# Layer 1's first two fronts and first maxima placed between the steps of layer 0's last batch

**Trace summary.** The page is one execution under the profiler, slowest core; times in us unless marked ns, Lnnn a source line. Parts: engine busy times, 40 slices in busy tenths (PEclk is TensorE's granted clock), DMA queues, the critical chain, the costliest instruction groups (busy, mean ns, idle before and its releaser), DMA issues.

```text
span 1810.7 us, 29502 instructions
## 1 busy us (share of the span) xinstructions
PE 1412.2 (78%) x10550; PEld 620.0 (34%) x10550; DVE 1134.3 (63%) x4007; ACT 927.8 (51%) x1711; POOL 533.4 (29%) x678
## 2 busy tenths in 40 slices
PE   4546676766653799999999999999999998998655
PEld 3334454533320233333333333333333333333212
DVE  1568686857633878767667677777677777652221
ACT  0215353545510165566666666666666666676422
POOL 3144342322446314132323232323232324101100
PEclk9665556568765699999999999999999999999766
DMA  6252212010001011111111121211121212101100
GB/s 210 39 77 29 33 24 32 3 18 1 1 0 53 26 22 41 19 43 19 38 23 39 23 38 23 39 23 39 23 39 23 39 23 39 23 10 27 17 13 6
DMA packets 61858, 56.90 MB, mean 31 GB/s; under 512 B 26051, under 2 KB 56899, under 8 KB 61144
## 3 DMA queue, kind: packets, MB, share of 16 engines
q1 hardware_dynamic: 46208, 35.10, 11.0%
q0 software_dynamic: 14400, 15.66, 4.7%
q10 hardware_dynamic: 1104, 4.26, 0.7%
HBM read 9.06 MB, written 1.05 MB: 6 GB/s over the span
## 4 chain that ended last, share of the span: by engine, by line
PE 41%; DVE 10%; issue 8%; ACT 6%; POOL 5%; DMA 3%; SPq 1%; POOLq 0%; DVEq 0%
PE PS L953 37%; PE PS L1013 4%; DMA room<-room 3%; DVE minus_max L1644 3%; ACT hidden L733 2%; POOL room L673 2%; DVE cross_minus_max L1820 1%; DVE out_normed L1624 1%; ACT probs L726 1%; DVE ctx_keys_stacked L1641 1%; ACT x_normed L714 1%; POOL x_normed L607 1%; POOL room L611 1%; ACT h_channels L714 1%; DVE stats L1612 1%
## 5 line engine op out<-in xcount | busy, mean ns | idle before, releaser
L726 ACT ACTIVATE probs<-PS 128x512 f32<-128x512 f32 x768 | 450.1, 595 | 333.3 <-PE PS L953 327.4
L1644 DVE TENSOR_REDUCE minus_max<-PS 128x1 f32<-128x512 f32 x512 | 347.3, 687 | 201.5 <-PE PS L953 199.2
L953 PE MATMUL PS<-room 128*128 128x512 bf16 (+1 forms) x776 | 286.1, 383 | 5.3 <-DVE minus_max L1644 4.0
L953 PE MATMUL PS<-probs,values 128*32 128x256 f32 (+1 forms) x4096 | 275.0, 366 | 1.2 <-ACT probs L790 1.2
L513 POOL TENSOR_TENSOR rstd<-ve,minus_half 128x4 f32<-128x4 f32 x48 | 49.3, 1027 | 762.3 <-DVE ve L1619 762.0
L1641 DVE CUSTOM_DVE_ANT_0 ctx_keys_stacked<-PS,self_bias 128x512 bf16<-128x512 f32 x256 | 172.2, 689 | 87.3 <-PE PS L953 84.7
L733 ACT ACTIVATE hidden<-PS 77x512 f32<-77x512 f32 x192 | 114.0, 594 | 78.1 <-PE PS L953 77.6
L953 PEld LDWEIGHTS PS<-probs,values 128*32 128x32 f32 (+1 forms) x4096 | 85.9, 119 | 149.5 <-issue 94.5
L953 PE MATMUL PS<-ctx_keys_stacked,room 128*128 128x154 bf16 (+1 forms) x640 | 74.2, 241 | 66.5 <-DVE cross_minus_max L1820 30.9
L953 PE MATMUL PS<-k_stacked,q_stacked 48*64 48x64 bf16 (+1 forms) x704 | 92.5, 287 | 38.8 <-issue 14.8
L953 PEld LDWEIGHTS PS<-room 128*128 128x128 bf16 (+1 forms) x776 | 78.2, 103 | 118.4 <-ACT probs L726 39.1
(11 more groups left out here) (212 smaller groups left out, 2349.6 us busy)
## 6 DMA issues: line engine op xcount, KB each, us to landing
k_stacked<-qk_parts POOLq DMA_DIRECT2D x144, 32.0 KB, 3.1
room<-qk_parts SPq DMA_DIRECT2D x144, 32.0 KB
room<-qk_parts POOLq DMA_DIRECT2D x144, 32.0 KB, 3.3
room<-room SPq DMA_DIRECT2D x72, 64.0 KB
room<-room POOLq DMA_DIRECT2D x72, 64.0 KB, 4.8
weights<-in_wpack ACTq DMA_DIRECT2D x1, 3200.0 KB
q_stacked<-qk_parts SPq DMA_DIRECT2D x48, 64.0 KB
k_stacked<-qk_parts SPq DMA_DIRECT2D x48, 64.0 KB
```

The costliest lines, as they stand in the source:

```text
L726: a_.activation(GP[:, 4 * (grp % 2) + p % 4, :], PS[:, BANK_B[p % 2], :], ACT.Exp).then_inc(S["b_exp"], 1)
L953: return t_.matmul(o, a, m, start=start, stop=stop, **kw)
L1644: v.tensor_reduce(mneg[:, t, 2 * j + i:2 * j + i + 1], PS[:, BANK_A[a % 2], :], AX.X, ALU.max, negate=True).then_inc(S["a_used"], 1)
```

**Old kernel.**

| what | value |
|---|---|
| time, median of 3 | 1813.98 us (1808.78 to 1820.41) |
| profiled execution, its span | 1812.47 us, 1810.7 us |
| busy TensorE matmul (PE) | 1412.2 us, 78% |
| busy VectorE (DVE) | 1134.3 us, 63% |
| busy ScalarE (ACT) | 927.8 us, 51% |
| busy GpSimd (POOL) | 533.4 us, 29% |
| 500 to 520 us | PE 6.27, DVE 11.06, ACT 1.73 us busy, PE clock 0.50 |
| 540 to 560 us | PE 5.27, DVE 3.23, ACT 1.55 us busy, PE clock 0.60 |
| 560 to 580 us | PE 3.85, DVE 6.39, ACT 0.00 us busy, PE clock 0.67 |
| 660 to 680 us | PE 20.00, DVE 14.94, ACT 13.04 us busy, PE clock 1.00 |

**Reference program.**

```python
# layer 0
h = _ln(x) * (1 + sc_msa) + sh_msa
qkv = jnp.roll(h @ w_qkv + b_qkv, -SHIFT, axis=1)      # windows of 64 rows
...
x = x + self_attn * g_msa                              # rolled back
top_s, top_i = jax.lax.top_k(scores, TOPK)             # cross attention, 77 keys, 16 kept
...
x = x + cross * g_mca
x = x + swiglu(_ln(x) * (1 + sc_mlp) + sh_mlp) * g_mlp
# layer 1
x_norm = _ln(x, norm1_w) * (1 + sc_msa) + sh_msa       # q, k with rotary embedding
self_out = _attn(q, k, v, attn_mask) @ attn_out_W      # 512 x 512 scores, 16 heads
x = x + g_msa * self_out
...
# layers 2 and 3: self attention, cross attention, feed-forward
```

**Change tried.** One list, `STEPS`, now gives the order of points for ScalarE, TensorE and VectorE; its steps call `layer0_step` and `main_step`, which hold the former loop bodies. The points of slot -2 that hold item 0's front follow points 26 to 41 of layer 0's slot 4 one by one. The points 12 to 63 of slot -1 (item 0's first 52 maxima, item 1's front) are spread over the first 16 points of slot 5, which hold the last batch's output and feed-forward. Rows are rolled back per batch. The stacked buffers QS2 and QZ0 change places between `room` and the weights, the front of item 1 has banks, norm buffers and a row buffer of its own, item 0's first maxima alternate other banks, and GpSimd's fills of the stacked buffers stand in slots 4 and 5.

```diff
+        STEPS = [(0, s, p) for s in range(-1, B) for p in range(POINTS0)]
+        for p in range(POINTS0):
+            STEPS.append((0, B, p))
+            if FRONT_AT <= p < FRONT_AT + 16:
+                STEPS.append((1, -2, 48 + p - FRONT_AT))
+        for p in range(LEAD):
+            STEPS.append((0, B + 1, p))
+            STEPS += [(1, -1, q) for q in range(*(A_FROM + (POINTS - A_FROM) * k // LEAD for k in (p, p + 1)))]
+        STEPS += [(1, s, p) for s in range(N + 2) for p in range(POINTS)]
...
+        def bank_a(n, a):
+            return (BANK_B if n == 0 and a < POINTS - A_FROM else BANK_A)[a % 2]
+        def front_banks(n):
+            return (BANK_V, BANK_1) if n == 1 else BANK_2
+        def front_norm(n):
+            return (XN1, st, mv, ve, rstd) if n == 1 else (XN2, st2, mv2, ve2, rstd2)
+        def rotary(n):
+            return (U[:, 0, :], U[:, 1, :]) if n < 2 else (HB[:, 0, :], HB[:, 1, :])
...
-            sp.wait_ge(S["zf_x"], B)
-            q = P - SHIFT
-            sp.dma_start(xs[SHIFT:P, :, :], xr[0:q, :, :]).then_inc(S["unrolled"], 16)
-            for b in range(B):
+            def unroll(b):
+                q = P - SHIFT
+                sp.wait_ge(S["zf_x"], b + 1)
+                if b:
+                    sp.wait_ge(S["unrolled"], 48 * b)
+                sp.dma_start(xs[SHIFT:P, T * b:T * b + T, :], xr[0:q, T * b:T * b + T, :]).then_inc(S["unrolled"], 16)
...
+            unroll(0)
             for s in SLOTS:
                 if item(s + 1)[0]:
                     queries_in(s + 1, 1)
+                if s == -1:
+                    unroll(1)
+                    unroll(2)
...
                 if item(s + 1)[0]:
                     self_rows_in(s + 1, 0)
+                if s == -1:
+                    unroll(3)
...
+                    if s == B and p == 0:
+                        pool.wait_ge(S["z_b_ready"], 4 * B)
+                        pool.wait_ge(S["t_pw"], 8 * (B - 1))
+                        zeros_and_ones(QS, 0, 0)
+                    if s == B and p == FRONT_AT + 2:
+                        deviation(S["c2_ve"], S["c2_rs"], ve2, rstd2, order2("front", 0))
+                    if s == B and p == score_point(7) + 2:
+                        pool.wait_ge(S["t_scores"], 8 * B)
+                        pool.wait_ge(S["t_pw"], 8 * B - 2)
+                        zeros_and_ones(QZ0, 1, 2)
+                    if s == B and p == POINTS0 - 1:
+                        pool.wait_ge(S["z_qk_in"], 384 * B)
+                        front_keys(0)
+                        keys_in(0, 1)
                     if s == B + 1 and p == 0:
-                        pool.wait_ge(S["z_b_ready"], 4 * B)
-                        pool.wait_ge(S["t_pw"], 8 * B)
-                        zeros_and_ones(QS, 0, 0)
-                        pool.wait_ge(S["late_consts"], 2)
+                        pool.wait_ge(S["t_pT"], 8 * B)
+                        pool.wait_ge(S["t_e"], 8 * B)
+                        zeros_and_ones(QZ1, 1, 4)
+                        g.memset(KS2, 0.0).then_inc(S["late_consts"], 1)
+                        pool.wait_ge(S["late_consts"], LATE_KEYS)
+                    if s == B + 1 and p == LEAD - 4:
+                        deviation(S["c2_ve"], S["c2_rs"], ve, rstd, order2("front", 1))
+                    if s == B + 1 and p == LEAD - 2:
+                        pool.wait_ge(S["zf_up_ps"], 4 * B)
+                        zeros_and_ones(QS2, 0, LATE_KEYS)
+                    if s == B + 1 and p == LEAD - 1:
+                        front_keys(1)
...
+            for stage, s, p in STEPS:
+                (layer0_step, main_step)[stage](s, p)
...
+FRONT_AT = 26
+LEAD = 16
 FF_AT = {4: ((0, 0), (1, 8), (2, 16)), 5: ((3, 7),)}
```

More of the change, by code:

```diff
@@ L393, in max_rows_in @@
                                  rows[24 * i:24 * i + 24, :]).then_inc(done, 16)
-            for s in SLOTS0:
+            for s in range(-1, B):
                 if s == 0:
@@ L440, in queries_in @@
                             S["late_rows"], 16)
+                    sp.wait_ge(S["late_consts"], LATE_ODD)
                 if n >= 2:
@@ L534, in zeros_and_ones, with three_parts, keys_in, front_keys @@
                     n += 1
+                pool.wait_ge(S["late_consts"], n)
+            def three_parts(src, dst, part, n):
+                g.tensor_copy(dst[:, 0, :], src).then_inc(part, 1)
+                pool.wait_ge(part, 4 * n + 1)
+                g.tensor_tensor(src, src, dst[:, 0, :], ALU.subtract).then_inc(part, 1)
+                pool.wait_ge(part, 4 * n + 2)
+                g.tensor_copy(dst[:, 1, :], src).then_inc(part, 1)
+                pool.wait_ge(part, 4 * n + 3)
+                g.tensor_tensor(dst[:, 2, :], src, dst[:, 1, :], ALU.subtract).then_inc(part, 1)
+            def keys_in(n, half):
+                if half == 0 and n == 1:
+                    pool.wait_ge(S["late_rows"], 32)
+                if n >= 2:
+                    pool.wait_ge(S["b_ready"], 64 * (n - 2) + 32 * half + 32)
+                for part in range(3):
+                    pool.wait_ge(S["f_kpart"], 4 * n + (1, 3, 4)[part])
+                    for r in range(len(KEY_PART)):
+                        if KEY_PART[r] == part:
+                            for i in range(2):
+                                pool.dma_start(KSs[n % 2][64 * i + 8 * r:64 * i + 8 * r + 8, 4 * half:4 * half + 4, :],
+                                               qkp[64 * i + 32 * half:64 * i + 32 * half + 32, 1, part, :]).then_inc(
+                                    S[("k_low", "k_high")[half]], 16)
+            def front_keys(n):
+                pool.wait_ge(S["f_k"], n + 1)
+                if n:
+                    pool.wait_ge(S["k_low"], 192 * n)
+                    pool.wait_ge(S["k_high"], 192 * n)
+                three_parts(qk[:, 1, :], qkp[:, 1, :, :], S["f_kpart"], n)
+                keys_in(n, 0)
             for s in SLOTS0:
@@ L601, in _ @@
                         g.tensor_tensor(pw, pw, E[:, u % 2, :, :], ALU.mult).then_inc(S["t_pw"], 1)
[L604 to L630, removed]
             def ctx_values_in(n):
@@ L643, in ctx_values_in @@
                 pool.wait_ge(S["xb_kv"], 2 * n + 2)
-            for s in SLOTS:
+            for s in range(N + 2):
                 n = s - 2
                 l, b = item(n)
[L648 to L651, removed]
+                if s == 0:
+                    pool.wait_ge(S["unrolled"], 48 * B)
+                    pool.wait_ge(S["t_pv"], 8 * B)
+                    pool.wait_ge(S["late_consts"], LATE_ODD)
                     g.memset(QX, 1.0).then_inc(S["late_consts"], 1)
@@ L858, in _ @@
-            for s in SLOTS:
+                if s == 0 and p == 0:
+                    act.wait_ge(S["ctx_turn"], 1)
+                    out_of(ctxLT[:, :], PS[:, PREP_ADA, 128:128 + B * NC], S["ctx_turn"])
+                    ctx_keys_out(0)
+                    ctx_keys_out(1)
+                if s == 0 and p in PREP_LATE:
+                    ctx_keys_out(2 + PREP_LATE.index(p))
+                if seq(e):
+                    if p == 0:
+                        act.wait_ge(S["t_pv"], 8 * e + 8)
+                        out_of(U0[:, :, :], PS[:, BANK_U[0]:BANK_U[1] + 1, :], S["z_u2"])
+                    if p == 3:
+                        act.wait_ge(S["z2_onT"], e + 1)
+                        out_of(H1[:, :], PS[:, BANK_T[0], :], S["z2_oT"])
+                    if p == 4:
+                        act.wait_ge(S["z2_yps"], e + 1)
+                        out_of(XN1[:, :, :].rearrange("p t c -> p (t c)"), PS[:, BANK_T[1], :], S["z2_y"],
+                               vec(0, e, 1, 3), vec(0, e, 1, 2))
@@ new lines, in layer0_step @@
+                if seq(s + 1):
+                    n = s + 1
+                    if p == Z_FRONT[3]:
+                        act.wait_ge(S["c1_xnT"], order1("front", n) + 1)
+                        out_of(HF[:, :], PS[:, BANK_Z[0], :], S["c1_h"], vec(0, n, 0, 1), vec(0, n, 0, 0))
+                    if p == Z_FRONT[4]:
+                        act.wait_ge(S["z_qk_ps"], n + 1)
+                        if n:
+                            act.wait_ge(S["z_qk_in"], 384 * n)
+                            act.wait_ge(S["z_kpart"], 4 * n)
+                        out_of(qk[:, 0, :], PS[:, BANK_Z[0], :], S["z_q"], bqs[:, BQ[0]:BQ[0] + 1], QSCALE)
+                        out_of(qk[:, 1, :], PS[:, BANK_Z[1], :], S["z_k"], col("bk0"))
+                    if p == Z_V:
+                        act.wait_ge(S["z_v_ps"], n + 1)
+                        for s2 in range(2):
+                            src = PS[:, BANK_Z[0], :].rearrange("p (t n) -> p t n", t=T)[:, :, 64 * s2:64 * s2 + 64]
+                            dst = VA[:, :, 256 * s2:256 * s2 + 256].rearrange("p t (h e) -> p t h e", e=32)
+                            out_of(dst[:, :, :, 16 * s2:16 * s2 + 8], src.rearrange("p t (h d) -> p t h d", d=8),
+                                   S["z_v_in"])
```

(236 more changed lines are left out.)

1087 lines of the change are left out of this document (410 added, 677 removed).

**After the run.** The edit saved 2.3% of the run time.

The kernel with the change takes 1772.1 us (median, 1770.63 to 1773.92) against 1813.22 us before, a ratio of 0.9767 with a 95% interval of 0.9742 to 0.9791: 41 us less. Its profiled execution took 1770.63 us over a span of 1768.8 us.

The account below looks back on a forecast made before the run. A chain of dependent steps, not engine throughput, was taken as the bound: 131 us become about 13 + 75 = 88, plus some 5 us, about 38 us less. Forecast 1776 us, range 1756 to 1797 us.

Parts of the forecast that it names:

- Top-k pays about 13 us: Last batch's top-k: about 5 us of front work before its last unit, about 8 us of stalls behind GpSimd's fills.
- The 36.5 us of roll and front leave the path: Between 543 us and the first maximum at 579.6 us: running item 0's front during top-k removes these 36.5 us.
- 75 us for tail, maxima and item 1's front: Last batch's tail through 52 maxima and item 1's front: about 75 us where 48 and 46 us stood.
- Part of the maxima fits into VectorE's waits: Last batch's tail, about 48 us, leaves VectorE mostly waiting; part of the 52 maxima's 36 us fits there.
- Item 1's roll and rows cost 5 us behind the first scores: Last batch's roll and item 1's rows, ahead of item 1's maxima: some 5 us added.
- The other side, 1822 us, if in-order queues overlap nothing: No tail overlap (48 + 46 us), top-k stretch paying about 45 us: 139 us for 131, about 1822 us; slower 0.03.

**Why the prediction came out right, and which of its steps did not.**

**The main cause.** Two overlaps shortened the path between layer 0's top-k (up to the transposes of its last unit on TensorE) and layer 1's first scores from 131 to 77 us. One puts item 0's front (the preparation of layer 1's first batch) among top-k, the other puts item 0's maxima and item 1's front (the second batch's) between the steps of the tail (the last batch's output projection and feed-forward in layer 0). With neither overlap, and all else of the change kept, the kernel took 1819.84 us, 0.4% more than before. With item 0's front among top-k but the maxima behind the tail it took 1802.65 us, and with both 1772.10 us. So in this order the front brings about 19 us (the step from 1.0039 to 0.9933 in the ratio to the kernel before), the maxima between the tail's steps about 30 us (0.9933 to 0.9767), and the rest of the change costs about 7 us (0.4%). These add up to the 42 us of the ratio. The shares depend on where GpSimd fills the stacked buffers: with the front among top-k, the maxima behind the tail and the fills moved behind the normalisations, the kernel took 1783.55 us. By the ratios that is 38 us less than with neither overlap, and it leaves 11 us for the maxima. Neither overlap with the fills moved was not run.

**Top-k pays about 13 us: nearly so.** It was put at 5 us of front work and 8 us of stalls behind GpSimd's fills. The transposes of top-k's last unit came 9.8 us later. That number cannot be split by this mark: two kernels with the same fills among top-k but without the front there had these transposes 0.7 and 8.5 us later than before. The last three periods of top-k, from GpSimd's fifth pick of the batch to its eighth, are steadier: 18.5 us before, 21.4 us in both kernels with the fills alone, 24.7 us with fills and front. So the fill there costs about 3 us and the front there about 3 us, and the rest of the 9.8 us lies earlier. In the whole change the fill of 7.07 us does keep the seventh pick waiting until it ends (494.18 us), but the last pick then waits 3.80 us for VectorE, which has front work ahead of it.

**The 36.5 us of roll and front leave the path: only in part.** 15.7 us stayed between the transposes of top-k's last unit and the first maximum. The front itself ends with top-k, but the split of its keys is on GpSimd behind the last pick, and 24 DMA issues of 0.54 us follow. The front's move alone was worth about 19 us with the maxima behind the tail and about 12 us with them between its steps (by intervals that barely part), where 36.5 less 13 would be 23.5 us. The 19 us are net of a loss: the 13 us of issues push GpSimd's fills into the way of the tail's normalisation, as told below.

**75 us for tail, maxima and item 1's front: 61 us from the first maximum, 77 us with that wait.** The two errors cancel: the wait that was not foreseen fills what the overlap gained beyond the estimate. That the sum came out near is in part luck. Nor is the wait simply lost time. With the maxima started at point 6 of the tail, so that tail steps fill it, and the fills moved behind the normalisations, the kernel took 1769.88 us against 1772.10 us, the same within the intervals, and the path was 77.2 us against 77.1 us. What holds the stretch behind the first maximum at 61 us stays open.

**Part of the maxima fits into VectorE's waits: right, but not the larger part of their gain.** The prediction saw only that. Of the 30 us that the maxima between the tail's steps bring, 19 us came from elsewhere: with the maxima behind the tail and the fills of QZ1, KS2 and QS2 moved behind the normalisations, the kernel took 1783.55 us instead of 1802.65 us, and only the last 11 us to 1772.10 us are the overlap itself. (With the fills moved in both kernels, the maxima behind the tail and those from its point 6 on differ by 14 us, 1783.55 and 1769.88 us.) A tail that runs by itself reaches its normalisation while GpSimd is filling: GpSimd's power for the standard deviation came 11 us late behind 10.6 us of fills, and item 1's normalisation took 7.27 us instead of 1.11 us. With the maxima between, the tail's normalisation comes after the fills have ended (power at 542.74 us, last fill begun at 529.05 us for 3.52 us), and item 1's is done ahead of the fill of QS2, which waits for the feed-forward.

The hold of 7.3 us fits what the Trainium skill's page "SBUF — State Buffer" says in "Who interferes with whom": GpSimd and VectorE share a port pair, `tensor_scalar` can ask for it, and whoever issues second is fully blocked. The traces agree as to the block. With the maxima behind the tail, two fills of 3.5 us held four such operations for 7.27 us; with item 0's front behind top-k, one of 128 x 8 elements took 3.57 us, to the end of a fill, instead of 0.70 us. In the whole change the maxima (0.69 us) and top-k's MAX8 (1.21 us for eight) kept their times beside fills. As to who came second the traces do not show it: the record of the four held operations begins at 587.34 us and that of the fill at 587.36 us.

**Item 1's roll and rows cost 5 us behind the first scores: 2.4 us.** From the first scores to the end it is 1184.5 us before and 1186.9 us after. The six other kernels that start from the change have 1188.8 to 1192.4 us there; what that comes from was not pursued. In the kernel with neither overlap, 1189.5 us there against 1184.5 us before outweighs its path of 128.3 us against 131 us.

**The other side, 1822 us, if in-order queues overlap nothing:** the condition was not met. The kernel that really has nothing between its steps took 1819.84 us, near that time but not by that mechanism: its path was 128.3 us, not the 139 us of that case.

**What to carry to other kernels.**

When a serial tail is followed by independent work of another layer, threading the two together paid here, but measure what the threading really does: nearly two thirds of its gain was a shift in time that kept one engine's buffer fills out of the normalisations, and moving those fills behind two waits gave that by itself. Put fills and other long work of a helper engine behind the short operations on the chain that need the same engine or the same port, by a wait on that chain's progress and not on when a buffer comes free. A stretch taken off the path ends where its slowest hand-over ends: look for the DMA issues and the queue that they stand in, not only for the arithmetic.

**What the runs showed of the hardware that was not expected.**

With the maxima behind the tail, a `tensor_scalar` of 128 x 4 elements, 0.17 us in the kernel before, took 4.45 us: it began at 521.91 us, while GpSimd was still issuing DMAs, 0.9 us ahead of GpSimd's fills, and ended as the first of them did. VectorE's masked maxima ran beside the fills of the changed kernel at 0.69 us each. And two fills back to back let none of four waiting normalisations be done before the first fill's end: the four took 7.27 us, the length of both fills.
